# Linear attention with another order of work in a round

### What does this kernel compute?

```python
qh = _split_heads(_layernorm(q @ wq, ln_gamma, ln_beta))
kh = _split_heads(_layernorm(k @ wk, ln_gamma, ln_beta))
vh = _split_heads(_layernorm(v @ wv, ln_gamma, ln_beta))
q_prime = jax.nn.relu(qh) + EPS_K
k_prime = (jax.nn.relu(kh) + EPS_K) * em
vh = vh * em
kv = jnp.einsum('bhnd,bhne->bhde', k_prime, vh)
z = 1.0 / (jnp.einsum('bhnd,bhd->bhn', q_prime, k_prime.sum(axis=-2)) + EPS_K)
att = jnp.einsum('bhnd,bhde,bhn->bhne', q_prime, kv, z)
att = att.reshape(bsz, -1, D_MODEL)
out = att @ dense_w + dense_b
return _layernorm(out, ln_gamma, ln_beta)
```

### What was edited?

Three loops are put in another order. No instruction is added, removed or altered. On VectorE the keys are rectified directly after the division, ahead of the addition to x, and the state is mixed at the end of the step, for round t, where it was mixed for round t - 1 near the start. On ScalarE the root of the output's variance comes ahead of keeping the attention. On TensorE the outer products follow the transposes of q, ahead of the transposes of the next x and the next projections.

```diff
@@ VectorE
                 if here(t - 3):
                     invert_y(t - 3)
-                if here(t - 1):
-                    mix_kv(t - 1)
                 if here(t):
                     invert(t)
                     scale_k(t)
                 if here(t - 1):
                     divide(t - 1)
+                if here(t):
+                    rectify_k(t)
                 if here(t - 3):
                     add_x(t - 3)
                 if here(t - 2):
                     stats_y(t - 2)
                 if here(t):
-                    rectify_k(t)
+                    mix_kv(t)
@@ ScalarE
                 if here(t):
                     square_q(t)
+                if here(t - 3):
+                    roots_y(t - 3)
                 if here(t - 2):
                     keep_attT(t - 2)
                 if here(t - 3):
-                    roots_y(t - 3)
                     scale_y(t - 3)
@@ TensorE
                 if here(t):
                     turn_q(t)
+                    outer(t)
                 if here(t + 1):
                     turn_x(t + 1)
                     project(t + 1)
                 if here(t - 1):
                     scramble(t - 1)
-                if here(t):
-                    outer(t)
```

### Where does the old version spend its time?

How to read it: one execution, slowest core, us unless ns; L and a number is a source line. 1 busy time by engine, 2 the same in 40 slices (tenths; PEclk the granted TensorE clock), 3 DMA queues, 4 the chain that set the end, 5 groups by cost and what they waited for, 6 DMA issues and landing times. The chain is left out here.

```text
span 1710.9 us, 41528 instructions
## 1 busy us (share of the span) xinstructions
PE 1256.8 (73%) x14170; PEld 1021.0 (60%) x14170; DVE 1040.0 (61%) x2557; ACT 818.9 (48%) x2300; POOL 550.3 (32%) x710
## 2 busy tenths in 40 slices
PE   4998996674999077650571999995079289999878
PEld 3886775454999066540461788874079256666646
DVE  5786774442555656642246688865035579999733
ACT  2554443323666056420340555542046169999843
POOL 3221210573445035405451333320634132222100
PEclk8999995787999578855785899995579679999979
DMA  6109500111221320001224100000121310000001
GB/s 202 33 21 165 92 2 1 35 49 56 64 64 53 101 96 16 1 1 37 73 65 141 52 14 13 12 2 1 45 60 58 111 30 12 10 12 10 2 13 37
DMA packets 100758, 79.48 MB, mean 46 GB/s; under 512 B 11504, under 2 KB 94448, under 8 KB 99696
## 3 DMA queue, kind: packets, MB, share of 16 engines
q1 hardware_dynamic: 91632, 58.86, 13.6%
q0 software_dynamic: 8960, 18.43, 3.2%
HBM read 46.71 MB, written 30.55 MB: 45 GB/s over the span
## 5 line engine op out<-in xcount | busy, mean ns | idle before, releaser
L269 ACT ACTIVATE big<-bankS 128x1024 f32<-128x1024 f32 x128 | 131.0, 1023 | 187.4 <-PE bankS L336 187.4
L1342 POOL DMA_INDIRECT outputs<-big,places x152 | 147.7, 971 | 182.6 <-DVE big L1375 179.3
L1392 ACT ACTIVATE key_on<-bankS,b 128x128 f32<-128x128 f32 x528 | 152.9, 368 | 105.2 <-PE bankS L1410 104.1
L1355 DVE COPY big<-w_big 128x512 f32 (+1 forms) x152 | 60.2, 396 | 214.0 <-PEq L1271 93.5
L185 DVE TENSOR_REDUCE xnT<-bankS 128x8 f32<-128x1024 f32 x128 | 156.4, 1222 | 33.1 <-PE bankS L329 33.0
L1410 PE MATMUL bankS<-key_on,big 128*128 128x128 f32 x1056 | 154.8, 289 | 15.1 <-issue 6.7
L329 PE MATMUL bankS<-kz,two 32*128 32x256 f32 x1024 | 153.6, 419 | 9.4 <-ACT two L298 5.1
L1404 PE MATMUL bankT<-ident,big 128*128 128x128 f32 x152 | 43.6, 291 | 153.2 <-DMA big<-rows_in 152.5
L550 ACT ACTIVATE big<-big,top 128x128 f32<-128x128 f32 x512 | 152.8, 389 | 2.6 <-DVE top L473 2.6
L1410 PEld LDWEIGHTS bankS<-key_on,big 128*128 128x128 f32 x1056 | 136.3, 200 | 27.2 <-issue 18.6
L336 PE MATMUL bankS<-two 32*128 32x256 f32 x1024 | 147.8, 406 | 2.8 <-issue 1.7
(11 more groups left out here) (294 smaller groups left out, 3182.3 us busy)
## 6 DMA issues: line engine op xcount, KB each, us to landing
big<-rows_in SPq DMA_DIRECT2D x38, 258.0 KB, 2.7
big<-outputs SPq DMA_DIRECT2D x16, 512.0 KB, 4.0
rows_in<-key_neg SPq DMA_DIRECT2D x5, 1548.0 KB, 15.7
ctxT<-in_ctxT SPq DMA_DIRECT2D x96, 64.0 KB, 1.8
w_big<-in_w SPq DMA_DIRECT2D x2, 2304.0 KB, 11.2
w_big<-in_w SPq DMA_DIRECT2D x2, 2048.0 KB, 10.4
outputs<-big,places POOLq DMA_INDIRECT x152
rows_in<-key_neg SPq DMA_DIRECT2D x2, 1032.0 KB, 19.9
```

The lines of the kernel that those rows point to most:

```text
L269: nc.scalar.activation(B.probsT[n % 2][:, pair * 1024:(pair + 1) * 1024], ST[:], ACT.Exp).then_inc(expd, 1)
L1342: nc.gpsimd.indirect_dma_start(core.outputs, bass.IndirectOffsetOnAxis(ap=core.places[:, t:t + 1], axis=0), X.y[:, t % 8 * D:(t % 8 + 1) * ...
L1392: last = nc.scalar.activation(X.hT[t.in8 % 4][:, k * P:(k + 1) * P], S[t.slot][:, k * P:(k + 1) * P], w.act, bias=w.b1[:, bass.ds(e * C + ...
```

### What were the times without the change?

| what | us |
|---|---|
| time before, median of 3 (1711.69 to 1715.15) | 1712.12 |
| the profiled execution: time | 1712.66 |
| the profiled execution: span | 1710.9 |
| statistics of keys and values (L731) start, rounds 0 to 3 | 603.48, 614.90, 626.73, 639.02 |
| the same, rounds 4 to 7 | 653.30, 667.01, 680.72, 694.43 |
| last statistics of x (L793) start | 734.84 |

### What happened to the run time?

Run time stayed within half a per cent, down by 0.34%.

| | us |
|---|---|
| before, median | 1710.99 |
| after, median | 1704.78 |
| ratio, with its 95% interval | 0.9966 (0.9953 to 0.9978) |
| forecast | 1705.6 (1701.5 to 1710.5) |

The kernel is 5.8 us faster by the ratio (3.8 to 8.0). The two profiled spans differ by 4.5 us, 1710.9 and 1706.4. In the traces the stretch from the first statistics of keys (L731) to the last statistics of x (L793) is 131.36 us before (734.84 - 603.48) and 126.77 after: 4.59 us less, so in these two traces the linear attention has it all.

The account below looks back on a forecast made before the run. With the old loop of 13.70 us cut, a VectorE and GpSimd loop of 13.07 us was to bound rounds; 3.1 us from four intervals plus 3.4 net in the drain made 6.5, so 1705.6 us, range 1701.5 to 1710.5.

Parts of the forecast that it names:

- the sum of 6.5: Whole kernel: us saved, from 3.1 over four intervals between rounds, 3.4 net in the drain, nothing in the first rounds.
- the forecast's loop: Rounds of 13.70 us before the change: scramble, copy, root, reciprocal, mix, attend, projections, scramble; the change cuts it.
- the loop of VectorE and GpSimd: Changed rounds: statistics, small steps, root, key scaling, addition to x, mix take over at 13.07 us, 0.63 under 13.70.
- a second loop through ScalarE: Changed rounds: output's scaling after root and copy, divide, rectify, outer products; about 12.7 us, just below the ruling loop.
- The first, 14.3 us, saves 1.2: First of four intervals following a fourth or later round: 14.3 us before, to be 1.2 us shorter.
- The other three 0.63 each: Remaining three of the four intervals following a fourth or later round: each to save 0.63 us.
- The first rounds gain nothing: First rounds, where outer products (1.06 us) stand ahead of the projections: no gain claimed.
- 5.6 less 2.2: Drain, the last steps: last mix ends 5.6 us earlier, part of that is lost again, 3.4 us net.
- The give-back: Drain's loss: some 1.2 us where keeping the attention follows a root, about 1 in the last tiles' own waits.
- -3.1 and -3.4: Forecast savings in us: 3.1 over four intervals between rounds, 3.4 net in the drain.
- The strongest way to the other side: TensorE's single idle becomes several, its clock falls over outer products and projections: about 1716 us; slower given 0.06.
- The other side's 14.2 us: Spacing between rounds' statistics if outer products and projections run at half speed; kernel about 1716 us.

### Why was the prediction right, and where its terms were off?

The forecast was 1705.6 us, 6.5 less than before; measured were 5.8 less (ratio 0.9966, interval 0.9953 to 0.9978, that is 3.8 to 8.0 us), and 4.6 less in the traced stretch of the linear attention itself, where the sum of 6.5 was 1.9 too large.

**The main cause.** In the kernel before, a round of 13.70 us was a loop: TensorE projects and scrambles, ScalarE squares the queries, copies the scrambled tile (1.32 us) and only then takes the root of the output's variance, VectorE waits 2.00 us for it, inverts it and only then mixes the state, and TensorE idles 2.79 us until it can attend; the output product, the next projections and the next scramble stand behind that. Mix and root have no data in common; they were tied by their order in the engines' queues alone. The change cuts the loop at two places, and either is enough. With the root alone put ahead of the copy in the kernel before, the kernel took 0.9953 of its time (0.9932 to 0.9973), the stretch 126.1 us. With that root alone put back in the changed kernel it took 0.9942 (0.9917 to 0.9967), the stretch 126.9 us. The whole change took 0.9966 (0.9953 to 0.9978) and 126.8 us: nothing shows that the second cut adds to the first.

One detail of the forecast's loop was off without harm: it enters ScalarE by the projection of the queries and their squares rather than by the scramble. The squares waited 1.85 us for the projection, and the copy followed them at 655.46 with no wait, when the scramble had ended at 655.30.

**What the forecast left out of that loop: TensorE's clock.** From the start of attending to the transposes of the queries TensorE works back to back, and that work lies on the loop of before. It took 5.40 us in a round of before (658.99 to 664.39, granted clock 0.68 in that stretch), and 3.73 at full clock in the changed kernel with its mix put back (674.33 to 678.06). In that kernel rounds from one attending to the next were 13.40 us at 0.87 and 12.60 at 1.00. With the root early alone, in the kernel before, they were 12.86 to 12.89 at 0.87, and 11.81 at 1.00. So cutting the link is worth 0.8 us a round at about the same clock (12.86 for 13.70), which agrees with the 0.9 us that the state, ready at 656.19, lay waiting until the mix began at 657.08. The clock was worth as much again, 0.8 to 1.1 us a round. The kernel before never had a full-clock round, so how long its order would take at full clock is not shown; by an estimate from these rows (13.70 less 1.67) it could be as little as 12.0 us if no other loop held it above. The changed kernel has 13.04 at full clock, more than the 12.60 with its mix put back: what its order bought is that TensorE's work is off the ruling loop and its long wait is gone, not a shorter round at one clock.

**The forecast that one loop goes and another takes over** held closely. I had summed 13.07 us for the loop of VectorE and GpSimd: statistics, small steps, root, scaling of the keys, beta and gain, addition to x, statistics, mix. The trace has 13.04 (670.14 to 683.18), and the parts agree: 3.77 us from the statistics to the scaling of the keys for 3.91, 5.15 from the scaling of the keys to the addition to x for 5.08, 2.31 from there to the mix for 2.31, 1.81 for the mix for 1.77. The Trainium skill, page "Perfetto Trace Analysis", section "Tensor Engine Instruction (MATMUL, LD_WEIGHTS)", says that ScalarE, VectorE and GpSimd take their instructions strictly first in, first out; the traces agree, as in the kernel before the mix, whose state had been ready for 0.9 us, stood behind the reciprocal of a root it does not read.

**The forecast of a second loop through ScalarE, at about 12.7 us, just below**, is supported, not shown to the tenth. In the changed rounds that loop runs, each step right behind the one before it, from the root of this round (673.11) over the scaling of the keys, division, rectifying, outer products, projections and squares to the copy. Only the output's scaling then idles, 0.18 us, for a reciprocal that stands behind the statistics (671.93). So it closes in about 12.9 us, 0.2 below the ruling 13.04. With the rectifying put back late a longer path through ScalarE and the addition to x ruled, and rounds took 18.5 us where my sum for that kernel, made without ScalarE's part, was 15.1; it does not test the 12.7.

**The terms of the sum.** "The first, 14.3 us, saves 1.2" failed: that interval became 14.82 us. In round 3 VectorE still waited for both roots of ScalarE, 0.99 us for the output's and 2.23 for that of the variances, where later rounds have no wait and 1.56 us.

```profile
644.97 0.18 DVE L745 RECIPROCAL lin<-lin 128x4 f32<-128x4 f32 x1 [0.99 <-ACT lin L934]
...
647.37 0.23 DVE L738 RECIPROCAL lin<-lin 128x12 f32<-128x12 f32 x1 [2.23 <-ACT lin L929]
```

"The other three 0.63 each" held at 0.67. "The first rounds gain nothing" was probably short: they seem to lose. The outer products stand ahead of the transposes of x, and in round 0 they last 1.95 us where they take 1.06 later; the transposes (L984, L983 before) come 9.78 us after the first statistics in place of 8.50. In the order of keys that is 1.52 us at round 3; seen at the output's statistics of round 1 it is 0.56. That is less than the 0.9 us by which two traces with one order differ in these rounds. Over all traces the sign is the same, if barely: in the four kernels with early outer products these statistics came 48.7 to 50.3 us after the first of keys, and in the three with the old order of mix and outer products in these rounds 47.8 to 48.7.

The drain was forecast at 5.6 less 2.2, and gave 5.45 (from the last statistics of keys to those of the output of round 6) less 0.82, that is 4.63 in place of 3.4. The last mix ended 13.1 us after its statistics (709.34 - 696.22), as forecast. The give-back was oversized: 0.82 us where keeping the attention follows a root (9.14 for 8.32 us), and nothing in the last tiles' own waits: from the last statistics of the output to the last addition to x it took 6.49 us for 6.50. With the new order in the last rounds only, the time was 0.9992 (0.9976 to 1.0009): this gain belongs to the drain by the count only, and came only with all rounds reordered. The measured 4.6 of the stretch are thus +0.04 until the last keys' statistics and -4.63 behind them, where I had put -3.1 and -3.4: the total was right partly by luck, because the terms' errors went opposite ways.

**The strongest way to the other side** did not happen. TensorE's one idleness of 2.79 us became two, 1.69 and 1.17, and the granted clock of a round rose from 0.88 to 1.00 of full (2.4 GHz), so its busy time fell from 10.92 to 9.96 us. The loop that rules the changed round has no matmul in its sum, so there the clock no longer sets the length; but in the loop that the change took away it did, as told above. The rise followed from the change, and no run has the one without the other, so their shares in the gain are not told apart. The Trainium skill, page "TensorE: Matmul & The Clock Gate", section "HAM oscillation — how this bites in real kernels", tells of waits between bursts of matmuls that let the clock fall back to half; the rounds before the change agree (0.88 with a wait of 2.79 us in each), and those after, with their two shorter waits, kept 1.00. But waits of one length were followed by either level: rounds with 2.50 us had 0.87 or 1.00 with the mix put back. The other side's 14.2 us needed half speed at the outer products and projections; in the changed rounds these ran at full clock.

### What carries over to other kernels?

Where no engine is full, write down each loop that closes over a round, with its waits, and look for links that only an engine's order makes: an operation off the data's path that stands ahead of one on it. Cut one such link at a time and time each alone: here one small root moved past one copy gave as much as the four moves together (0.9953 and 0.9966, with intervals that overlap). Look too at the clock at which an engine's part of the loop runs, and compare rounds at one clock before a gain is put down to a link. A loop that is cut hands over to the next one, so sum that one too, and do not put an operation early in one queue (the mix behind all else, the outer products ahead of the projections) without moving what it waits for: two of the single undoings made the kernel 0.8% and 1.1% slower than before.

### What did the runs show that I had not expected?

TensorE's clock changed from one round to the next under the same order of work. Two rounds of the changed kernel with the mix alone back in its old place, counted from one statistics of keys to the next (busy us of PE, weight loads, DVE, ACT and POOL, granted clock, DMA):

```profile
669.26:682.67 13.41, 10.31 (x84) 9.40 (x83) 10.22 (x38) 8.69 (x30) 7.94 (x16) 1.00 0.08 21
682.67:695.27 12.60, 9.50 (x76) 8.59 (x76) 10.17 (x38) 8.69 (x30) 7.88 (x15) 1.00 0.01 2
```

The two rounds ahead of these took 13.40 us at 0.87, so the first row looks as if the clock did not matter: 13.41 us at 1.00. But the part of a round from its statistics to its attending (5.07 us in the first row, 4.26 in the second) still pays for the clock behind the attending before it, so the gain shows one round late, as 12.60. Counted from one attending to the next, clock and length change together (13.39 at 0.87, then 12.60 at 1.00). Where a window begins decides what it seems to show.

In the kernel before every full round had 0.88, with 2.79 us of idleness ahead of the attention; in the whole change every one had 1.00, with waits of 1.69 and 1.17 us; in the kernel before with the early root alone, with about 2 us, rounds from one attending to the next had 1.00, 0.87, 1.00, 0.87 and 0.87 in turn.

The same order of rounds is not the same length in the first rounds: the statistics of the output of round 0 came 33.71 us after the first of keys in the kernel before, 32.78 in the kernel that keeps its order there. The granted clock differed as well: the second and third of these rounds took 11.83 and 12.29 us at 0.79 and 0.92 in the one, 11.29 and 11.22 at 0.92 and 1.00 in the other. So differences under a microsecond in the first rounds of one trace should not be leaned on.
